# Finding each expert tile's tokens by counting, in place of scattering token numbers

### What does this kernel compute?

```python
scores = sigmoid(x @ w_router)
swb = scores + b_router
# the best 4 of 8 groups of experts stay open, then
topk_idx = top_k(masked_scores, 8)
topk_w = 2.5 * scores[topk_idx] / sum(scores[topk_idx])
sort = argsort(topk_idx.reshape(-1))         # (token, expert) pairs by expert
x_sorted = x[sort // 8]
g = ragged_dot(x_sorted, we_gate, group_sizes)
u = ragged_dot(x_sorted, we_up, group_sizes)
o = ragged_dot(silu(g) * u, we_down, group_sizes)
y = zeros.at[sort // 8].add(o * w_sorted)
out = x + y + shared(x)
```

### Which lines change?

The token numbers are no longer scattered. PE makes running counts of each expert's tokens within each block of 128 (a product with a triangle, less the block before), ACT copies them out, and SP stores them to memory in bf16 and loads them back at the end of the token stage as `ranks`, 64 blocks by 64 experts by 128. The table stage makes for each tile where its expert's blocks begin. In the expert stage, 8 tiles ahead, DVE marks the blocks that end before each of the tile's 128 slots (a compare), PE multiplies the marks with the expert's counts, and DVE counts how many running counts are not above the slot's rank: that is the token's number. The router's product has 64 columns for 128, `ps_h` one buffer for two. DVE's making of slot numbers (`place`) and the lists of token numbers go; in the table stage DVE gets compares and sums over 640 tiles to feed the two products shown.

```diff
@@ token_tiles: SP @@
                 if s == 0 and behind >= 2:
                     store_weights(g - 2)
+                if s == 2 and behind >= 2:
+                    store_counts(g - 2, half)
...
+            for half in range(2):
+                sp.wait_ge(counts_stored[half], 16 * (G // 2 - 1))
+            load_ranks(0, SUB * (G - 2))
+            for half, g in enumerate((G - 2, G - 1)):
+                store_counts(g, half)
+            for half in range(2):
+                sp.wait_ge(counts_stored[half], 16 * G // 2)
+            load_ranks(SUB * (G - 2), NB)
@@ token_tiles: POOL @@
-            def scatter(g, half, tiles):
-
-                pool.wait_ge(idx_ready, g + 1)
-                pool.sem_inc(scatter_begun, 1)
-                for s in tiles:
-                    for j in range(TOPK):
-                        pool.indirect_dma_start(k.slots, bass.IndirectOffsetOnAxis(slot_idx[:, half, s, j:j + 1], 0),
-                                                token_idx[:, half, s:s + 1], None).then_inc(scattered[half], 16)
-
             def step(g, half, s, behind, ahead):
                 if s == 1 and ahead >= 1:
                     deviation(g + 1)
-                if behind >= 2:
-                    scatter(g - 2, half, (s,))
 
             deviation(0)
             walk(pool, step)
-            for half in range(2):
-                scatter(G - 2 + half, half, range(SUB))
-            for half in range(2):
-                pool.wait_ge(scattered[half], 16 * SUB * TOPK * G // 2)
@@ token_tiles: PE @@
                     last = nc.tensor.matmul(ps_r[:, s, :], xT[:, s % 2, c, :],
-                                            w_r[:, c, :, :], start=(c == 0), stop=(c == DC - 1))
+                                            w_r[:, c, :], start=(c == 0), stop=(c == DC - 1))
...
-            def rank(g):
+            def count(g, half):
 
 
                 pe.wait_ge(chosen_ready, g + 1)
-                pe.wait_ge(rank_read, g + 1)
-                for s in range(SUB + 1):
-                    for t in range(min(s + 1, SUB)):
-                        last = nc.tensor.matmul(ps_rank[:, s, :], (k.tri if t == s else k.ones)[:], chosen[:, t, :],
-                                                start=(t == 0), stop=(t == min(s, SUB - 1)))
-                last.then_inc(rank_done, 1)
+                after(pe, counts_kept, g)
+                for s in range(SUB):
+                    if s > 0:
+                        previous = chosen[:, half, s - 1, :]
+                    elif not isinstance(g, int) or g > 0:
+                        previous = chosen[:, 1 - half, SUB - 1, :]
+                    else:
+                        previous = None
+                    last = nc.tensor.matmul(ps_count[:, s, :], chosen[:, half, s, :], k.tri[:], start=True,
+                                            stop=previous is None)
+                    if previous is not None:
+                        last = nc.tensor.matmul(ps_count[:, s, :], previous, k.neg_tri[:], start=False, stop=True)
+                last.then_inc(counted, 1)
@@ token_tiles: ACT @@
+            def keep_counts(g, half):
+                act.wait_ge(counted, g + 1)
+                after(act, counts_stored[half], 8 * (g - half))
+                nc.scalar.copy(counts[:, half], ps_count[:]).then_inc(counts_kept, 1)
@@ tile_table: POOL and PE @@
-        @block.gpsimd
-        def _(pool):
-            pool.wait_ge(rows_ready, 1)
-            for q in range(Q):
-                pool.indirect_dma_start(lists[:, q, :], None, k.slots.rearrange("(r c) o -> r (c o)", c=P),
-                                        bass.IndirectOffsetOnAxis(list_row[:, q:q + 1], 0)) \
-                    .then_inc(lists_loaded[q], 16)
...
+            totals = k.ranks[:, :, P - 1]
+            nc.tensor.matmul(ps_total[:], k.left[:], totals, start=True, stop=True).then_inc(totalled, 1)
+            nc.tensor.matmul(ps_base[:], totals, k.ahead[:], start=True, stop=True).then_inc(totalled, 1)
+            nc.tensor.matmul(ps_step[:], k.is_ahead[:], totals, start=True, stop=True).then_inc(totalled, 1)
...
+            for i, (at, to) in enumerate(((0, 512), (512, TABLE))):
+                nc.tensor.matmul(ps_begin[i][:, 0:to - at], base[:], of_tile[:, at:to], start=True,
+                                 stop=True).then_inc(spread_out, 1)
+                nc.tensor.matmul(ps_first[i][:, 0:to - at], begins_row[:], of_tile[:, at:to], start=True,
+                                 stop=True).then_inc(spread_out, 1)
@@ expert_tiles: PE @@
+            def find(i, s):
+                e = pe.snap(entry(pe, i, 0, 2 * WSLOTS * E - 1) // (2 * WSLOTS), min_val=0, max_val=E - 1)
+                pe.wait_ge(marked, i + 1)
+                after(pe, picked, i)
+                nc.tensor.matmul(ps_find[:], past[:, s % 2, :],
+                                 k.ranks[:, bass.ds(e, 1), :].rearrange("j o t -> j (o t)"), start=True,
+                                 stop=True).then_inc(found, 1)
...
-                after(pe, hT_low_ready, i - 1)
+                after(pe, hT_low_ready, i)
...
                     words.load(i, s)
                 if exists(i + 1):
                     turn_x(i + 1, (s + 1) % UNROLL)
+                if exists(i + AHEAD_FIND):
+                    find(i + AHEAD_FIND, (s + AHEAD_FIND) % UNROLL)
                 gate_up(i, s)
...
+            for i in range(AHEAD_FIND):
+                find(i, i)
             turn_x(0, 0)
@@ expert_tiles: ACT @@
+                after(act, retired, i - YS + 2)
+                nc.scalar.copy(y_ids[:, bass.ds(slot, 1)], tile_ids[:, bass.ds(i, 1)])
...
             def take_ids(i, column):
-                nc.scalar.copy(x_ids[:, bass.ds(column, 1)], all_ids[:, bass.ds(i, 1)]).then_inc(ids_ready, 1)
+                act.wait_ge(picked, i + 1)
+                nc.scalar.copy(x_ids[:, bass.ds(column, 1)], tile_ids[:, bass.ds(i, 1)]).then_inc(ids_ready, 1)
@@ expert_tiles: DVE @@
-                nc.vector.tensor_copy(y_ids[:, bass.ds(slot, 1)], all_ids[:, bass.ds(i, 1)])
                 nc.vector.tensor_scalar(y[:, bass.ds(slot, 1), :].rearrange("p o d -> p (o d)"), ps_y[s % 2][:],
                                         weight[:, s % SHORT:s % SHORT + 1], None, ALU.mult).then_inc(y_made, 1)
+
+            def mark(i, s):
+                after(v, found, i - 1)
+                nc.vector.tensor_scalar(past[:, s % 2, :], k.slot_row[:], k.begin[:, bass.ds(i, 1)], None,
+                                        ALU.is_ge).then_inc(marked, 1)
+
+            def pick(i, s):
+                v.wait_ge(found, i + 1)
+                nc.vector.tensor_tensor(rest[:, s % 2:s % 2 + 1], k.rank[:, bass.ds(i, 1)],
+                                        ps_find[:, P:P + 1], ALU.subtract)
+                v.drain()
+                nc.vector.scalar_tensor_tensor(out=below[:], in0=ps_find[:, 0:P],
+                                               scalar=rest[:, s % 2:s % 2 + 1], in1=k.last_weight[:], op0=ALU.is_le,
+                                               op1=ALU.mult, accum_out=tokens[:, s % 2:s % 2 + 1])
+                v.drain()
+                nc.vector.tensor_tensor(tile_ids[:, bass.ds(i, 1)], tokens[:, s % 2:s % 2 + 1],
+                                        ps_find[:, P + 1:P + 2], ALU.add).then_inc(picked, 1)
...
                 split_low(i, s, 1)
+                if exists(i + AHEAD_FIND):
+                    pick(i + AHEAD_FIND, s)
+                if exists(i + AHEAD_FIND + 1):
+                    mark(i + AHEAD_FIND + 1, s + 1)
                 hidden(i, s)
...
+            mark(0, 0)
+            for i in range(AHEAD_FIND):
+                mark(i + 1, i + 1)
+                pick(i, i)
```

More of the change, by code:

```diff
@@ L549, in token_tiles @@
         weights_stored = sem("weights_stored")
[L550 to L554, removed]
+        counted = sem("counted")
+        counts_kept = sem("counts_kept")
+        counts_stored = [sem(f"counts_stored{i}") for i in range(2)]
+        ranks_loaded = sem("ranks_loaded")
         block = ctx.enter_context(nc.Block())
@@ L580, in _ @@
             sp.dma_start(w_down[:], k.ws_down.rearrange("(p c) d -> p c d", c=FC)).then_inc(w_loaded, 16)
-            for j in range(2):
-                sp.dma_start(w_r[:, :, j, :], k.w_router.rearrange("(p c) e -> p c e", c=DC)).then_inc(w_loaded, 16)
+            sp.dma_start(w_r[:], k.w_router.rearrange("(p c) e -> p c e", c=DC)).then_inc(w_loaded, 16)
             def load_x(g, s):
@@ L595, in store_weights, with store_counts, load_ranks @@
                     sp.dma_start(rows[s, g, :, D:ROW], weights[:, s, :]).then_inc(weights_stored, 16)
+            def store_counts(g, half):
+                sp.wait_ge(counts_kept, g + 1)
+                sp.dma_start(k.counts[bass.ds(SUB * g, SUB)].rearrange("s e t -> e s t"), counts[:, half]) \
+                    .then_inc(counts_stored[half], 16)
+            def load_ranks(at, to):
```

(96 more changed lines are left out.)

163 lines of the change are left out of this document (90 added, 73 removed).

### What does the profiler show before the change?

One profiled execution on the slowest core, in us unless ns is written; L12 is line 12 of the kernel. 1 busy time (PEld: TensorE's weight loads), 2 busy tenths in 40 slices (PEclk: granted clock), 3 DMA queues, 4 the chain that ended last, 5 costly groups with the idle time before them and its releaser, 6 DMA issues.

```text
span 4290.0 us, 103285 instructions
## 1 busy us (share of the span) xinstructions
PE 3610.6 (84%) x16365; PEld 2784.7 (65%) x16366; DVE 2057.5 (48%) x4649; ACT 1297.6 (30%) x3439; POOL 2124.3 (50%) x1721
## 2 busy tenths in 40 slices
PE   6727665566623999999999998999999999999996
PEld 3314333333312888888888887888888888888885
DVE  5364333333322455655555554555555455555543
ACT  2212111111101333433344333333333334433431
POOL 1103544544564555555555554555555555555543
PEclk9859878787766999999999999999999999999998
DMA  3422222221102677776677666666766667766754
GB/s 126 112 58 80 52 52 55 47 61 49 46 17 52 129 154 157 168 154 137 149 168 158 141 127 151 144 142 140 163 131 130 144 138 168 158 153 126 170 104 77
DMA packets 225307, 503.21 MB, mean 117 GB/s; under 512 B 55637, under 2 KB 55637, under 8 KB 224362
## 3 DMA queue, kind: packets, MB, share of 16 engines
q0 software_dynamic: 145568, 321.56, 39.6%
q1 hardware_dynamic: 79178, 177.97, 13.4%
q10 hardware_dynamic: 512, 3.15, 0.3%
HBM read 1115.06 MB, written 192.78 MB: 305 GB/s over the span
## 4 chain that ended last, share of the span: by engine, by line
PE 54%; issue 4%; DVE 3%; DMA 3%; ACT 2%; DVEq 2%; ACTq 1%; SPq 0%; POOLq 0%; POOL 0%
PE e_ps_gu L1377 31%; PE e_ps_y L1394 15%; PE e_ps_x L1362 5%; PE e_ps_h L1404 2%; DVE e_w_low L1499 2%; DMA out<-e_y,e_y_ids 2%; ACT e_w_high L1439 1%; DMA e_w_raw<-in_L_ffn_we_down 1%; DVEq L1254 1%; DVE e_y L1527 1%; ACTq L1254 0%; ACT e_silu L1456 0%; SPq L1299 0%; DVEq L1499 0%; DVEq L1526 0%
## 5 line engine op out<-in xcount | busy, mean ns | idle before, releaser
L1336 POOL DMA_INDIRECT out<-e_y,e_y_ids x576 | 984.3, 1709 | 1172.1 <-ACT e_weight L1449 486.6
L642 POOL DMA_INDIRECT slot_tokens<-t_token_idx,t_slot_idx x512 | 493.8, 965 | 455.9 <-DVE token_f L972 306.0
L1377 PE MATMUL e_ps_gu<-e_w_high,e_xT_high 128*128 x2304 | 680.9, 417 | 30.3 <-DVEq L1502 21.7
L1328 POOL DMA_INDIRECT e_x<-token_rows,e_x_ids x576 | 589.9, 1024 | 189.8 <-issue 169.4
L1377 PE MATMUL e_ps_gu<-e_w_high,e_xT_low 128*128 x2304 | 636.5, 398 | 0.0
L1377 PE MATMUL e_ps_gu<-e_w_low,e_xT_high 128*128 x2304 | 635.3, 398 | 0.0
L1519 DVE TENSOR_TENSOR e_h<-e_silu,e_ps_gu 128x256 f32<-128x256 f32 x576 | 242.7, 421 | 741.5 <-ACT e_silu L1456 652.6
L1507 DVE TENSOR_TENSOR e_xT_low<-e_ps_x,e_xT_high 128x512 fp32r<-128x512 f32 x576 | 398.6, 692 | 283.6 <-issue 124.0
L1377 PEld LDWEIGHTS e_ps_gu<-e_w_high,e_xT_low 128*128 128x128 f32 x2304 | 436.2, 189 | 107.4
L1377 PEld LDWEIGHTS e_ps_gu<-e_w_low,e_xT_high 128*128 128x128 f32 x2304 | 436.2, 189 | 105.8
L1377 PEld LDWEIGHTS e_ps_gu<-e_w_high,e_xT_high 128*128 128x128 f32 x2304 | 398.8, 193 | 88.4 <-issue 37.8
(11 more groups left out here) (214 smaller groups left out, 3700.5 us busy)
## 6 DMA issues: line engine op xcount, KB each, us to landing
e_w_raw<-in_L_ffn_we_gate SPq DMA_DIRECT2D x576, 512.0 KB
e_w_raw<-in_L_ffn_we_up SPq DMA_DIRECT2D x576, 512.0 KB
e_w_raw<-in_L_ffn_we_down SPq DMA_DIRECT2D x576, 512.0 KB
a_x<-in_L_attn_x SPq DMA_DIRECT2D x64, 256.0 KB, 3.6
t_x_in<-in_L_attn_x SPq DMA_DIRECT2D x64, 256.0 KB, 2.6
token_rows<-t_xn SPq DMA_DIRECT2D x64, 256.0 KB
out<-t_y_out SPq DMA_DIRECT2D x64, 256.0 KB, 2.0
e_x<-token_rows,e_x_ids POOLq DMA_INDIRECT x576
```

What stands on the lines that cost most here:

```text
L642: pool.indirect_dma_start(k.slots, bass.IndirectOffsetOnAxis(slot_idx[:, half, s, j:j + 1], 0), token_idx[:, half, s:s + 1], None).then_in ...
L1328: pool.indirect_dma_start(x[:, s % XS, :], None, k.rows, bass.IndirectOffsetOnAxis(x_ids[:, s:s + 1], 0)) \
L1336: pool.indirect_dma_start(k.out, bass.IndirectOffsetOnAxis(y_ids[:, s:s + 1], 0), y[:, s % YS, :], None, compute_op=ALU.add).then_inc(adde ...
L1377: last = nc.tensor.matmul(ps_gu[s % 2][:], x[:, s % 2, c, :], w[:, c], start=(n == 0), stop=(n == 3 * DC - 1))
```

### What were the times without the change?

| | |
|---|---|
| time, median of 3 | 4295.11 us |
| the profiled execution, its own time | 4291.87 us |
| its span | 4290.0 us |
| PE busy | 3610.6 us (84%) |
| DVE busy | 2057.5 us (48%) |
| ACT busy | 1297.6 us (30%) |
| POOL busy | 2124.3 us (50%) |
| scatters of token numbers on POOL | 512, 965 ns each, 493.8 us |
| first DVE instruction of the table stage | 1328.98 us |
| first gather of the expert stage | 1349.65 us |

### What happened to the run time?

Run time went down by 3.2%.

The kernel after takes 4152.59 us, the median of 4 runs (4148.20 to 4155.44), beside 4292.85 us for the kernel before, the median of 4 (4281.78 to 4298.28). The ratio is 0.9676, with a 95% interval of 0.9653 to 0.9698: 140 us faster, where 330 were forecast. The profiled execution took 4155.44 us with a span of 4153.6 us.

The account below looks back on a forecast made before the run. It took no engine as full in the token stage, held up by scatter writes, and PE as bounding the expert stage. 4295 - 365 - 62 + 10 + 55 + 32 = 3965 us, range 3870 to 4090.

Parts of the forecast that it names:

- 14 groups: Token stage, groups 2 to 15: without the four-byte writes, 61 us each becomes 34 to 36, 365 us less likeliest.
- the tail of scatters: End of token stage: DVE's 70.58 us idle during POOL's scatters goes, a store and load (8 us) come: 62 us less.
- table and first finds: Before the gathers: table products, 640-wide DVE operations and finding the first eight tiles add about 10 us.
- the long idles: Token stage: idles often without an engine as releaser, taken as late instructions or hand-overs behind 4096 four-byte writes a group.
- the one more product of each tile: Expert stage, PE: one bf16 product of 130 columns for each of 576 tiles, 0.06 to 0.15 us, about 55 in all.
- wait for the mark at 64 changes of expert: Expert stage: where weights are split, PE waits for the mark behind them, 0.5 us at each change, 32 us more.
- The two low terms: Expert stage: the added product, about 55 us, and the wait for the mark at changes of expert, 32 us; together 87.
- The strongest rival: Token stage: long idles belong to the code, not the scatters, and stay, giving 4330 us; slower was given 0.06.

### Why was the prediction right in direction and wrong in size?

The forecast was 3965 us, and 4152.59 were measured, outside its range: the kernel became 140 us faster and not 330. The main cause of the measured outcome is that the token stage lost 372 us of its 874, because POOL no longer issues 512 indirect transfers in it. With 512 such transfers put back alone the kernel took 4539.3 us, with a group of four subtiles at 58.2 us for 35. What kept the gain small is the expert stage, which grew by 304 us.

The steps, one by one:

- That 14 groups would fall from 61 to 34 to 36 us, 365 us in all: right. They took 35.9 us each to the last product, 371.6 us less.
- That the tail of scatters, in which DVE sat idle for 70.58 us, would go, and table and first finds cost 10 us more, 52 us net: right and a little low. From the last product to the first gather it is 36.4 us for 99.5, 63 less.
- That the long idles were late instructions or hand-overs behind the four-byte writes: the late hand-overs are shown, and they are PE's signals to ACT and DVE (one for 6.9 us, one for 21.5), but the writes are not their cause. With 512 plain transfers by POOL, to the same addresses and with the same packets, a group took 34.8 us and the kernel 4178.6. With indirect transfers of 16 elements for 128 it took 4595.2. It is the indirect issue on POOL. The forecast had the right size here by luck in the mechanism: the change took away both the issue and the writes.
- **The step that failed** is the term for the one more product of each tile in the expert stage: 0.06 to 0.15 us, about 55 us in all. An undisturbed tile went from 4.92 to 5.28 us, 0.36 us for each of 576 or 207 us. The price came from a row of four like bf16 products of 64 columns, 0.28 us together: a price inside a run of its own kind, in which the four starts lie 0.03 us apart. With the find product issued twice a tile took only 0.05 us more, and the kernel 4164.1 us. So the product's own work had been put about right, and it was the smaller part. The other 0.31 us are paid once a tile, where PE goes from the fp32 transposes to this product and from it to the gate-up products. There the weight loads start with their product, twice a tile, and from the first transpose to the first gate-up product it is 0.72 us for 0.39. The traces tie this to the size of the load, 64 by 128: in the token stage, bf16 products with full loads of 128 by 128 kept a lead of 0.12 us behind fp32 transposes, and such with loads of 128 by 64 kept none.
- That PE would also wait for the mark at 64 changes of expert, 0.5 us each, 32 us in all: right in kind and three times too low. The rest of the 304 us is 97, 1.5 us for each of 63 changes, and PE's waits show 82.2 us for the mark, behind weight splits such as one of 2.35 us. With pick and mark moved ahead of the splits the kernel took 4117.3 us, 35 less, and PE waited 45.7 us for the splits in their place.

The two low terms together are 217 us (304 - 87), and 24 more than forecast was won ahead of the expert stage; that is the difference of the forecast from the measured time, within 6 us, most of which is that the forecast began from 4295 and the profiled span of before from 4290.

The strongest rival, 4330 us with the long idles belonging to the code, fell: the same code without indirect transfers has groups of 35 us.

What stays open: what inside POOL's indirect issue makes PE's signals late, and why the half-size weight loads lose their lead. The runs show the size of both, and which instructions they hang on. No run gave the find product a full load of 128 by 128, which by the token stage's rows could save part of the 0.31 us. That the find product beside others of its own kind, two tiles' worth at once, would cost less was not tried.

### What carries over to other kernels?

Price a small instruction on the engine that bounds the stage by what stands on both sides of it, and look at the leads of the weight loads there: here one 0.05 us product with a half-size load cost 0.36 us between two runs with full loads, and times 576 that was nearly half of what the change had won elsewhere (207 of 441 us). When ACT and DVE start late on finished products of PE, with nothing else to do, while POOL issues indirect transfers closely, look at POOL although it is not full, and try a plain transfer or fewer indirect ones. Where an added step stands in an engine's order behind a burst of work, price it by the burst (2.35 us here) and not by its own length (0.28 us).

### What did the runs show of the hardware that was not expected?

- Indirect transfers issued by POOL one per 1.26 us make PE's signals to ACT and DVE late (89 of 281 by more than 1 us, and none of DVE's and ACT's own): ACT started 6.9 us after the product that it reads had ended, without other work, and DVE and ACT stood idle 6.8 to 9.0 us ahead of four such steps of one group. A group took 58.2 us with 128 elements per transfer, 62.2 with 16, 44.4 with half as many transfers, and 34.8 with plain ones. In the expert stage, with two indirect transfers in about 5 us, none of PE's 2642 matched signals from 1000 to 4000 us in the kernel after is over 1 us late.
- An indirect transfer of 16 four-byte elements takes POOL 847 ns, one of 128 takes 959, a plain one of 128 takes 537, and all three add 32 packets to the queue.
- A bf16 product of 130 columns, with a weight load of 64 by 128, costs 0.36 us a tile between fp32 transposes and fp32r products, and a second one beside it 0.05.
- Behind fp32 transposes a bf16 load of 128 by 128 started 0.12 us ahead of its product, one of 128 by 64 or of 64 by 128 with it. Behind them, the step to the next product with a full or nearly full load took 0.03 us after the first, 0.15 to 0.16 after the other two, whose own part of that is 0.05.
